# Attention inside a two-layer transformer kernel on one Trainium2 core: the maximum pass takes two heads at a time on two halves of TensorE's rows, with one VectorE reduction for both

## The chip, the core and the metric

The kernel runs on one core of one Trainium2 chip. The metric is the device time of one execution in microseconds (us). Five engines run their own instruction streams and meet at semaphores: TensorE (PE: matmuls, which write to PSUM, a memory of 8 banks of 512 fp32 columns on 128 partitions; PEld is its loading of the stationary operand), VectorE (DVE), ScalarE (ACT), GpSimd (POOL) and SyncE (SP, which issues most DMAs). TensorE's clock is granted at one of two levels, 1.2 or 2.4 GHz; the profile writes them as 0.5 and 1.0.

## What is computed

Two layers of attention and feed-forward on x of shape (1, 2048, 128). The change touches the first layer's attention alone: causal softmax attention with 16 heads of width 8.

```python
Q, K, V = (heads(WQ), heads(WK), heads(WV))
score = jnp.einsum('bhqd,bhkd->bhqk', Q, K) / jnp.sqrt(8)
score = score + mask
score = score - jnp.max(score, axis=-1, keepdims=True)
score = jnp.exp(score)
score = score / jnp.sum(score, axis=-1, keepdims=True)
out = jnp.einsum('bhqk,bhkd->bhqd', score, V)
```

The rest of the block is a projection, a convolution with nine small paths, a second block-local attention and a routed feed-forward of 8 experts.

## The kernel before, in words

**Operands.** Q and K are each split in three bf16 parts, so that bf16 products of parts add up to fp32 accuracy. The parts go to DRAM (`qk_parts_dram`, SP, L373) and come back as heads: in `KS` and `QS` each head has 9 pairs (part of K, part of Q) of 8 rows each, stacked on partitions 0 to 71, in a block of `ROWS` = 96. Rows 96 to 103 of the second pass hold ones (in K) and the maxima (in Q). Four heads form a group `g`; there are four groups, in two buffers `g % 2`. `RUNS` is the list of DMA pieces that make the stack: 8 DMAs for a group.

**Work items.** An item is (g, c): the 4 heads of group g and 512 queries (chunk c). Items are (0,0), (0,1), (0,2), (0,3) and then, for each further group, c = 3, 2, 1, 0.

**Two passes.** The *maximum pass* computes the scores with queries on partitions, to find each row's maximum. It is cut in *pieces* (it, qi, j, kc): 128 queries, one head j, up to 512 keys. `score_piece` issues one bf16 matmul of 96 rows (where the piece touches the diagonal also a 128x128 matmul `causal`, which adds the mask) into one of three PSUM banks, 3 + a % 3, and VectorE takes the maximum of that bank (`maxima`, L904). 640 pieces: 448 of 512 keys and 64 each of 384, 256 and 128. When all of an item's pieces are reduced, VectorE splits the maxima in two bf16 parts (`split_maxima`), TensorE turns them (`turn_maxima`, L1318, bank 6) and VectorE copies them into the rows of `QS` (`maxima_rows`, L922).

The *second pass* goes by *units* (it, kb): 4 heads, 128 keys, up to 512 queries; 160 units. For each unit TensorE issues four `scores` matmuls of 104 rows (banks 0 to 2 in turn), ScalarE takes exp of each (L672), and two units later TensorE issues `values`: four heads side by side on four 32-column groups of the array, fp32, into bank 7. At an item's end VectorE copies bank 7 out (`copy_item`, L931), TensorE turns it (`turn_output`, L1326, bank 6) and VectorE divides (`finish_item`).

**Order.** All engines are in order. Item 0's 16 pieces run first. Each later item's pieces are *hosted* by earlier units, spread so that an item is done 3 units before it is needed: 32 pieces in unit 0, then 6 a unit (5.33 from unit 9), 4 a unit from unit 21, 3 from unit 117, and none in the last seven. Inside a unit they stand between the four scores.

Of the kernel before, what the change touches and what calls it, by code (L numbers as in the profile page):

```python
# [28 lines left out]
def adaln_two_layers(  # L29
# [31 lines left out]
    with ctx:  # L61
# [158 lines left out]
        a_ready = sem("a_ready")  # L220
        a_maxed = sem("a_maxed")
        m_parts = sem("m_parts")
        m_turned = sem("m_turned")
        m_rows = sem("m_rows")
# [6 lines left out]
        o_turned = sem("o_turned")  # L231
        o_rden = sem("o_rden")
        o_normed = sem("o_normed")
# [79 lines left out]
        RUNS = ([(0, 3)] * 3, [(0, 3), (1, 2), (0, 1), (2, 1), (0, 2)])  # L313
        pairs = list(zip(*[[p for a, n in runs for p in range(a, a + n)] for runs in RUNS]))
        assert sorted(pairs) == [(k, q) for k in range(3) for q in range(3)] and DK * len(pairs) <= ROWS
        LOADS = sum(len(runs) for runs in RUNS)

# [13 lines left out]
        pieces = [(it, qi, j, kc) for it in range(ITEMS) for qi in range(CT) for j in range(HG)  # L331
                  for kc in range(items[it][1] + 1)]
        piece_end = [sum(CT * HG * (c + 1) for g, c in items[:it + 1]) for it in range(ITEMS)]
# [23 lines left out]
        turn_order = [('maxima', 0)] + [e for u in range(UNITS) for e in turns[u]] + [('output', ITEMS - 1)]  # L357
        assert all(len(f) < 2 for f in found.values())

# [4 lines left out]
        mps = ps[:, 6, :].bitcast(BF16)  # L364
# [6 lines left out]
        def _(sp):  # L371
# [36 lines left out]
            def load_heads(b, first, lo, hi, s):  # L408

                for k, dst in ((1, KS), (0, QS)):  # L410
                    at = 0
                    for a, n in RUNS[1 - k]:
                        src = qk_dram[k, first:first + HG, a:a + n, :, lo:hi].rearrange("j a d s -> (a d) j s")
                        load(dst[at:at + DK * n, b, :, lo:hi], src, s)
                        at += DK * n

            def load_ones(b):

                sp.wait_ge(heads_free[b], 1)
                for j in range(HG):  # L420
                    load(KS[ROWS + 2 * j:ROWS + 2 * j + 2, b, j, :], onerow[:, :], heads_loaded[b])
# [7 lines left out]
            load_heads(0, 0, 0, CW * (CH - 1), heads_loaded[0])  # L429
# [233 lines left out]


# [125 lines left out]
        def _(dve):  # L790
# [108 lines left out]
            def maxima(numbers):  # L899
                for a in numbers:  # L900
                    it, qi, j, kc = pieces[a]
                    w = CW if kc < items[it][1] else P * (qi + 1)
                    dve.wait_ge(a_ready, a + 1)
                    dve.tensor_reduce(tmax[:, it % 2, HG * qi + j, kc:kc + 1], ps[:, 3 + a % 3, 0:w],  # L904
                                      AX.X, ALU.max).then_inc(a_maxed, 1)

            def split_maxima(it):

                dve.wait_ge(a_maxed, piece_end[it])
# [8 lines left out]
            def maxima_rows(it):  # L918

                g, c = items[it]  # L920
                dve.wait_ge(m_turned, it + 1)
                dve.tensor_copy(QS[ROWS:ROWS + 2 * HG, g % 2, :, CW * c:CW * c + CW],  # L922
                                mps[ROWS:ROWS + 2 * HG, 0:CW].unsqueeze(1).to_broadcast([2 * HG, HG, CW]))\
                   .then_inc(m_rows, 1)
# [8 lines left out]
            def finish_item(it):  # L933

                g, c = items[it]
                dve.wait_ge(o_turned, it + 1)
                o4 = ps[:, 6, :].rearrange("p (t h c) -> p t h c", t=CT, h=HG)
                if it > 0:
                    dve.wait_ge(o_normed, it)
# [6 lines left out]
                   .then_inc(o_normed, 1)  # L946
# [286 lines left out]
        def _(pe):  # L1233
# [58 lines left out]

            def score_piece(a):

                it, qi, j, kc = pieces[a]
                g, c = items[it]
                w = CW if kc < c else P * (qi + 1)
                if a >= 3:
                    pe.wait_ge(a_maxed, a - 2)
                o = ps[:, 3 + a % 3, 0:w]  # L1300
                ins = mm(o, QS[0:ROWS, g % 2, j, P * (CT * c + qi):P * (CT * c + qi) + P],
                         KS[0:ROWS, g % 2, j, CW * kc:CW * kc + w], True, kc < c)
                if kc == c:
                    ins = mm(o[:, w - P:w], identb[:, :], causal[:, :], False, True)
                ins.then_inc(a_ready, 1)

            def bank6_read(what, it):

                before = turn_order.index((what, it)) - 1
                if before >= 0:  # L1310
                    last, n = turn_order[before]
                    pe.wait_ge(m_rows if last == 'maxima' else o_normed, n + 1)

            def turn_maxima(it):
                pe.wait_ge(m_parts, it + 1)
                bank6_read('maxima', it)
# [3 lines left out]
                ins.then_inc(m_turned, 1)  # L1320

            def turn_output(it):
                pe.wait_ge(o_copied, it + 1)
                bank6_read('output', it)
                for q in range(CT):
                    ins = pe.transpose(ps[:, 6, P * q:P * q + P], oT[:, it % 2, P * q:P * q + P], identf[:, :])  # L1326
                    if q == 0 and it % CH == CH - 1:
                        ins.then_inc(heads_free[items[it][0] % 2], 1)
                ins.then_inc(o_turned, 1)

            def scores(u, j):
# [5 lines left out]
                if n >= 3:  # L1337
                    pe.wait_ge(b_exped, n - 2)
                mm(ps[:, n % 3, off:CW], KS[0:ROWS + 2 * HG, g % 2, j, P * kb:P * kb + P],
                   QS[0:ROWS + 2 * HG, g % 2, j, CW * c + off:CW * c + CW]).then_inc(b_ready, 1)  # L1340
# [21 lines left out]
            for u, (it, kb) in enumerate(units):  # L1362
                g, c = items[it]
                if kb == 0:
                    pe.wait_ge(m_rows, it + 1)
# [3 lines left out]
                hs = hosted(u)  # L1369
                for j in range(HG):  # L1370
                    scores(u, j)
                    if j == 3 and u >= 2:
# [308 lines left out]
```

## Time and profile before

| | us |
|---|---|
| median of 3 runs | 832.29 (830.98 to 832.81) |
| span of the profiled execution | 831.3 |
| attention of the first layer, in that profile | from 54.1 to 522.7 |
| TensorE busy, whole span | 717.1 (86%) |
| VectorE busy | 601.5 (72%) |
| ScalarE busy | 435.9 (52%) |

The profiled execution's own time is not listed beside its span; the span is 1.0 us under the median. A busy TensorE is not TensorE at its peak: the end of a matmul is modelled with its way through the array, so rows of back-to-back matmuls overlap, and it is the distance from start to start that tells what one costs. All matmuls of one helper have the line L1235; they are told apart by their operands: `KS,QS` of 96 rows is a piece, `QS,KS` of 104 rows a score, `pT,Vg` the values.

### The profile page before, as it was taken

To read this page: it belongs to the slowest core of one execution; us is meant where nothing else is said; L and a number is where in the kernel's file an instruction comes from. 1 tells how busy PE (TensorE), PEld (TensorE's weight loads), DVE (VectorE), ACT (ScalarE), POOL (GpSimd) and SP (SyncE) were. 2 spreads that over 40 slices of the span, in tenths; PEclk is the share of its full clock that TensorE was granted. 3 is DMA by queue.
4 is the path that set the end of the run, shared out by engine and by line. 5 is a ranking of instruction groups with operands and counts; after the bars stand their busy time and mean duration, and the time that the engine had idled before them with its cause. 6 is when DMAs were issued, how large, how long until landed. Compare 5 with 4: busy or idle time off the path is not lost.

```text
span 831.3 us, 12185 instructions
## 1 busy us (share of the span) xinstructions
PE 717.1 (86%) x4454; PEld 353.2 (42%) x4454; DVE 601.5 (72%) x1377; ACT 435.9 (52%) x827; POOL 151.7 (18%) x204
## 2 busy tenths in 40 slices
PE   5639989999999999999999999599799999832990
PEld 3512322233334333343333333345567777721780
DVE  6639889988888999888996753648795676750333
ACT  2501446576776666666667777233355556301530
POOL 5700000100003111010110112201130003254442
PEclk9855699999999999999999999889899999955995
DMA  5669600000430002500000000500000000002105
GB/s 129 151 120 135 161 1 1 1 2 1 59 57 2 2 1 40 76 1 1 2 2 0 2 1 1 227 1 1 1 1 1 1 2 27 11 16 66 32 27 165
DMA packets 30223, 31.66 MB, mean 38 GB/s; under 512 B 3892, under 2 KB 26492, under 8 KB 29892
## 3 DMA queue, kind: packets, MB, share of 16 engines
q1 hardware_dynamic: 28372, 28.35, 15.9%
q0 software_dynamic: 1792, 2.54, 1.0%
q8 instruction: 35, 0.57, 0.3%
q14 instruction: 24, 0.20, 0.1%
HBM read 20.64 MB, written 11.12 MB: 38 GB/s over the span
## 4 chain that ended last, share of the span: by engine, by line
PE 69%; DVE 19%; DMA 4%; issue 3%; ACT 2%; SPq 2%; POOL 1%; POOLq 0%; DVEq 0%; ACTq 0%
PE ps L1235 66%; DVE tmax L904 8%; SPq L373 2%; DMA QS<-qk_parts_dram 2%; DVE stats L801 1%; DVE KS L1058 1%; POOL slot_in_dram L595 1%; DVE nrm L815 1%; DVE QS L922 1%; PE ps L1326 1%; DMA KS<-picked_dram 1%; ACT pT L672 1%; DVE mv L806 1%; PE ps L1595 1%; DVE pT L1006 0%
## 5 line engine op out<-in xcount | busy, mean ns | idle before, releaser
L904 DVE TENSOR_REDUCE tmax<-ps 128x1 f32<-128x512 f32 (+3 forms) x640 | 349.1, 603 | 69.7 <-PE ps L1235 67.3
L672 ACT ACTIVATE pT<-ps 128x512 f32<-128x512 f32 (+3 forms) x640 | 298.5, 537 | 187.0 <-PE ps L1235 184.6
L1235 PE MATMUL ps<-KS,QS 96*128 96x512 bf16 (+3 forms) x640 | 228.3, 370 | 27.6 <-DMA QS<-qk_parts_dram 18.2
L1235 PE MATMUL ps<-QS,KS 104*128 104x512 bf16 (+3 forms) x640 | 221.8, 354 | 3.3 <-ACT pT L672 1.6
L1235 PE MATMUL ps<-pT,Vg 128*32 128x512 f32 (+3 forms) x1280 | 151.3, 545 | 0.4 <-ACT pT L672 0.2
L1235 PEld LDWEIGHTS ps<-KS,QS 96*128 96x128 bf16 x640 | 63.5, 99 | 178.8 <-DVE tmax L904 132.2
L573 POOL TENSOR_SCALAR_AFFINE_SELECT pT<-pT 128x512 f32<-128x512 f32 x64 | 40.8, 637 | 418.5 <-ACT pT L672 418.5
L1235 PEld LDWEIGHTS ps<-QS,KS 104*128 104x128 bf16 x640 | 62.6, 99 | 72.1 <-ACT pT L672 32.0
L1235 PE MATMUL ps<-hT,pfold 128*128 128x512 f32 x128 | 60.1, 592 | 0.0
L743 ACT ACTIVATE KS<-ps 128x1024 f32<-128x1024 f32 x32 | 32.8, 1024 | 51.3 <-PE ps L1235 51.3
L1235 PE MATMUL ps<-causal,identb 128*128 128x128 bf16 x256 | 59.7, 234 | 0.0
L508 POOL TENSOR_TENSOR rstd<-ve,neghalf 128x4 f32<-128x4 f32 x20 | 20.5, 1024 | 156.7 <-DVE ve L810 156.7
L1235 PEld LDWEIGHTS ps<-pT,Vg 128*32 128x32 f32 x1280 | 25.5, 108 | 51.7 <-ACT pT L672 41.4
L1235 PE MATMUL ps<-KS 128*128 128x128 f32 x256 | 35.7, 282 | 5.7 <-DVE KS L1058 5.4
L1058 DVE SCALAR_TENSOR_TENSOR KS<-ps,KS 128x1024 f32<-128x1024 f32 x32 | 38.8, 1214 | 1.2 <-ACT KS L744 1.2
L1235 PEld LDWEIGHTS ps<-Vg,pT 128*128 128x128 f32 x256 | 33.4, 192 | 13.9 <-issue 13.2
L595 POOL DMA_INDIRECT slot_in_dram<-nrm,slot_w x32 | 31.4, 982 | 35.3 <-issue 20.1
L1066 DVE TENSOR_TENSOR pT<-ps,blockmask 128x512 f32<-128x512 f32 x32 | 22.1, 690 | 21.4 <-PE ps L1235 21.1
L1235 PEld LDWEIGHTS ps<-KS 128*128 128x128 f32 x256 | 31.1, 192 | 8.6 <-DVE KS L1058 8.6
L744 ACT ACTIVATE KS<-KS 128x1024 f32<-128x1024 f32 x32 | 33.8, 1057 | 1.0
L1235 PEld LDWEIGHTS ps<-causal,identb 128*128 128x128 bf16 x256 | 26.5, 103 | 13.0 <-issue 0.7
L1235 PE MATMUL ps<-Vg,pT 128*128 128x17 f32 x256 | 30.9, 253 | 0.0
(200 smaller groups left out, 671.8 us busy)
## 6 DMA issues: line engine op xcount, KB each, us to landing
QS<-in_L_ffn_w_dram SPq DMA_DIRECT2D x2, 2048.0 KB, 10.1
KS<-qk_parts_dram SPq DMA_DIRECT2D x9, 384.0 KB
qk_parts_dram<-shared SPq DMA_DIRECT2D x24, 128.0 KB, 2.5
picked_dram<-zeros SPq DMA_DIRECT2D x1, 2048.0 KB, 22.3
KS<-picked_dram SPq DMA_DIRECT2D x8, 256.0 KB, 4.7
QS<-qk_parts_dram SPq DMA_DIRECT2D x6, 256.0 KB
slot_in_dram<-zeros SPq DMA_DIRECT2D x1, 1320.0 KB, 17.1
QS<-qk_parts_dram SPq DMA_DIRECT2D x3, 384.0 KB
```

The lines of the kernel that those rows point to most:

```text
L373: sp.dma_start(dst, src).then_inc(s, 16)
L508: pool.tensor_tensor(rstd[:, k % 2, :], ve[:, k % 2, :], neghalf[:, :], ALU.pow).then_inc(rstd_ready, 1)
L573: pool.affine_select(out=pm, in_=pm, compare_op=ALU.is_ge, fill=0.0, base=0, pattern=[[0, HG], [1, P]], channel_multiplier=-1).then_inc(di ...
L595: pool.indirect_dma_start(slot_in[:, :], bass.IndirectOffsetOnAxis(ap=slot_w[:, k, i:i + 1], axis=0), nrm[:, i, :], None, bounds_check=SLO ...
L672: act.activation(pT[:, u % 3, j, off:CW], ps[:, n % 3, off:CW], ACT.Exp, scale=SCALE)\
L743: link(act.activation(eq_, ps[:, 2 + 2 * (n % 2):4 + 2 * (n % 2), :], ACT.Relu, scale=-1.0))
L744: act.activation(eq_, eq_, ACT.Exp, scale=-1.0).then_inc(f_exp, 1)
L801: ins = dve.bn_stats(stats[:, i, :], rows(i))
L904: dve.tensor_reduce(tmax[:, it % 2, HG * qi + j, kc:kc + 1], ps[:, 3 + a % 3, 0:w], AX.X, ALU.max).then_inc(a_maxed, 1)
L1058: dve.scalar_tensor_tensor(feat[:, n % 2, :, :], ps[:, 2 + 2 * (n % 2):4 + 2 * (n % 2), :], 1.0, expq[:, n % 2, :, :], ALU.add, ALU.max).t ...
L1066: dve.tensor_tensor(am[:, n % 2, :].rearrange("p (t q) -> p t q", t=CT), ps[:, 6, :].rearrange("p (t q) -> p t q", t=CT), blockmask[:, :]. ...
L1235: return pe.matmul(o, lhsT, rhs, start=start, stop=stop, skip_group_check=True)
```

## The change

Two heads, 2 pr and 2 pr + 1, form one piece of the maximum pass. The even head's first 8 pairs lie on partitions 0 to 63 (the ninth at 64 to 71, the maxima at 96), the odd head's on 64 to 127 (its ninth at 0 to 7, its maxima at 32). `score_piece` issues two matmuls of 64 rows, one on the lower and one on the upper half of the array's rows, into two neighbouring banks; the maximum pass so leaves out the ninth pair (the two lowest parts). VectorE reduces both banks in one instruction. The three banks and bank 6 become a ring of two bank pairs (3-4 and 5-6) that pieces, turned maxima and turned outputs take in one order; an entry waits until the entry two before it is read. Hosted pieces now stand in two blocks, after score 1 and after the values. A group is loaded by 18 DMAs of two heads each in place of 8 of four heads, and for the first group ScalarE issues the 10 of Q. Odd heads' scores run over 128 rows.

```diff
-        RUNS = ([(0, 3)] * 3, [(0, 3), (1, 2), (0, 1), (2, 1), (0, 2)])
+        RUNS = ([(0, 3), (0, 3), (0, 2), (2, 1)], [(0, 2), (0, 3), (1, 2), (0, 1), (2, 1)])
+        HALF = P // 2
+        LAST_ROW = (HALF, 0)
+        MAX_ROW = (ROWS, 32)
+        SCORE_ROWS = (ROWS + 2 * HG, P)
+        LOADS = 2 * sum(len(runs) for runs in RUNS)
...
+        def ring_bank(e):
+            return 3 + 2 * (ring[e] % 2)
...
-            load_heads(0, 0, 0, CW * (CH - 1), heads_loaded[0])
+            load_heads(0, 0, 0, CW * (CH - 1), heads_loaded[0], (1,))
...
+            for dst, src in head_loads(0, 0, 0, 0, CW * (CH - 1)):
+                act.dma_start(dst, src).then_inc(heads_loaded[0], 16)
...
-                    dve.wait_ge(a_ready, a + 1)
-                    dve.tensor_reduce(tmax[:, it % 2, HG * qi + j, kc:kc + 1], ps[:, 3 + a % 3, 0:w],
-                                      AX.X, ALU.max).then_inc(a_maxed, 1)
+                    at, bank = HG * qi + 2 * pr, ring_bank(('piece', a))
+                    dve.wait_ge(ring_filled, ring['piece', a] + 1)
+                    dve.tensor_reduce(tmax[:, it % 2, at:at + 2, kc], ps[:, bank:bank + 2, 0:w],
+                                      AX.X, ALU.max).then_inc(ring_free, 1)
...
+                both = rows.unsqueeze(1).to_broadcast([2 * HG, HG // 2, CW])
+                dve.tensor_copy(QS[MAX_ROW[0]:MAX_ROW[0] + 2 * HG, g % 2, 0:HG:2, CW * c:CW * c + CW], both)
+                dve.tensor_copy(QS[MAX_ROW[1]:MAX_ROW[1] + 2 * HG, g % 2, 1:HG:2, CW * c:CW * c + CW], both)\
+                   .then_inc(ring_free, 1)
...
+            def ring_turn(e):
+
+                if ring[e] >= 2:
+                    pe.wait_ge(ring_free, ring[e] - 1)
+                return ring_bank(e)
...
-                ins = mm(o, QS[0:ROWS, g % 2, j, P * (CT * c + qi):P * (CT * c + qi) + P],
-                         KS[0:ROWS, g % 2, j, CW * kc:CW * kc + w], True, kc < c)
+                for odd in range(2):
+                    j, rows = 2 * pr + odd, slice(HALF * odd, HALF * odd + HALF)
+                    ins = mm(ps[:, bank + odd, 0:w], QS[rows, g % 2, j, P * (CT * c + qi):P * (CT * c + qi) + P],
+                             KS[rows, g % 2, j, CW * kc:CW * kc + w], True, kc < c)
...
+                scores(u, 0)
+                scores(u, 1)
+                hosted_pieces(first_half(hs))
+                scores(u, 2)
+                scores(u, 3)
+                if u >= 2:
+                    for k in range(HG):
+                        values(u - 2, k)
+                hosted_pieces(second_half(hs))
```

TensorE's order in unit 56, the first of item (1,2), before. `QS,KS` is a score, `KS,QS` a piece, `pT,Vg` the values.

```order
L1235 MATMUL ps<-QS,KS 128x512 [waits b_exped,m_rows]
L1235 MATMUL ps<-KS,QS 128x512 [waits a_maxed]
L1235 MATMUL ps<-QS,KS 128x512 [waits b_exped]
L1235 MATMUL ps<-KS,QS 128x512 [waits a_maxed]
L1235 MATMUL ps<-causal,identb 128x128
L1235 MATMUL ps<-QS,KS 128x512 [waits b_exped]
L1235 MATMUL ps<-KS,QS 128x512 [waits a_maxed]
L1235 MATMUL ps<-QS,KS 128x512 [waits b_exped]
L1235 MATMUL ps<-pT,Vg 32x256 [waits diag_cut,b_exped]
L1235 MATMUL ps<-pT,Vg 32x256 x3
L1235 MATMUL ps<-KS,QS 128x512 [waits a_maxed]
L1235 MATMUL ps<-causal,identb 128x128
```

The same unit on TensorE after the change:

```order
L1272 MATMUL ps<-QS,KS 128x512 [waits b_exped,ring_free]
L1272 MATMUL ps<-QS,KS 128x512 [waits b_exped]
L1272 MATMUL ps<-KS,QS 128x512 [waits ring_free]
L1272 MATMUL ps<-KS,QS 128x512
L1272 MATMUL ps<-QS,KS 128x512 [waits b_exped] x2
L1272 MATMUL ps<-pT,Vg 32x256 [waits diag_cut,b_exped]
L1272 MATMUL ps<-pT,Vg 32x256 x3
L1272 MATMUL ps<-KS,QS 128x512 [waits ring_free]
L1272 MATMUL ps<-KS,QS 128x512
L1272 MATMUL ps<-causal,identb 128x128 x2
```

Four pieces between scores have become two pairs, one between scores 1 and 2 and one behind the values.

A turned output (`identf,shared`) on TensorE before; unit 58 ends with it:

```order
L1235 MATMUL ps<-KS,QS 128x256 [waits a_maxed]
L1235 MATMUL ps<-causal,identb 128x128
L1326 MATMUL ps<-identf,shared 128x128 [waits m_rows,o_copied]
L1326 MATMUL ps<-identf,shared 128x128 x3
L1235 MATMUL ps<-QS,KS 128x512 [waits b_exped]
L1235 MATMUL ps<-KS,QS 128x384 [waits a_maxed]
```

and after:

```order
L1272 MATMUL ps<-KS,QS 128x256
L1272 MATMUL ps<-causal,identb 128x128 x2
L1363 MATMUL ps<-identf,shared 128x128 [waits ring_free,o_copied]
L1363 MATMUL ps<-identf,shared 128x128 x3
L1272 MATMUL ps<-QS,KS 128x512 [waits b_exped] x2
L1272 MATMUL ps<-KS,QS 128x384 [waits ring_free]
```

The turned output is now an entry of the ring, so the next pair but one in the order of entries waits for what stood before it.

## Rows read from the trace of the kernel before

**Rows 1.** Page, part 2: busy tenths in 40 equal slices, and TensorE's granted clock

```profile
PE   5639989999999999999999999599799999832990
DVE  6639889988888999888996753648795676750333
PEclk9855699999999999999999999889899999955995
```

**Rows 2.** Page, part 4: the chain that ended last, by engine

```profile
PE 69%; DVE 19%; DMA 4%; issue 3%; ACT 2%; SPq 2%; POOL 1%; POOLq 0%; DVEq 0%; ACTq 0%
```

**Rows 3.** Stretches: us; busy (count) of PE, PEld, DVE, ACT, POOL; clock, DMA share, GB/s

```profile
63.80:97.40 33.60, 32.86 (x115) 10.44 (x116) 28.08 (x56) 7.75 (x18) 2.55 (x4) 0.50 0.96 174
97.40:157.40 60.00, 54.82 (x332) 16.61 (x330) 55.92 (x102) 35.83 (x67) 2.98 (x5) 1.00 0.01 2
157.40:416.90 259.50, 256.04 (x1734) 92.50 (x1733) 231.40 (x440) 176.54 (x380) 28.51 (x67) 1.00 0.13 19
416.90:513.50 96.60, 94.89 (x664) 34.50 (x663) 66.58 (x130) 72.73 (x160) 9.95 (x17) 1.00 0.00 1
```

**Rows 4.** The same, VectorE's maxima (L904) alone: busy (count), clock, DMA share, GB/s

```profile
63.80:97.40 33.60, 26.39 (x52) 0.50 0.96 174
97.40:157.40 60.00, 52.34 (x92) 1.00 0.01 2
157.40:416.90 259.50, 208.42 (x380) 1.00 0.13 19
```

**Rows 5.** Timeline of TensorE, end of a full unit: start us, us, instruction

```profile
222.12 0.38 PE L1235 MATMUL ps<-KS,QS 96*128 96x512 bf16 x1
222.34 0.38 PE L1235 MATMUL ps<-QS,KS 104*128 104x512 bf16 x1
222.65 1.06 PE L1235 MATMUL ps<-pT,Vg 128*32 128x512 f32 x8
223.65 0.39 PE L1235 MATMUL ps<-KS,QS 96*128 96x512 bf16 x1
```

**Rows 6.** Waits between 157.4 and 416.9: total us, times, longest

```profile
DVE tmax L904 <- PE ps L1235: 25.0, 55, 0.9
PE ps L1235 <- DVE tmax L904: 3.2, 10, 0.8
```

**Rows 7.** Timeline of TensorE after the attention: a matmul of 33 rows

```profile
545.19 0.59 PE L1235 MATMUL ps<-cT,w1s 128*96 128x512 f32 x1
545.71 1.05 PE L1235 MATMUL ps<-wo,shared 33*128 33x9 f32 x8
```

**Rows 8.** Timeline of TensorE at the lower clock

```profile
88.39 0.42 PE L1235 MATMUL ps<-QS,KS 104*128 104x256 bf16 x1
88.73 1.94 PE L1235 MATMUL ps<-pT,Vg 128*32 128x512 f32 x8
```

**Rows 9.** Groups by form: count, busy us, mean ns of one, idle before

```profile
L904 DVE TENSOR_REDUCE tmax<-ps 128x1 f32<-128x512 f32 x448 | 285.6, 682 | 31.7 <-PE ps L1235 29.8
L1058 DVE SCALAR_TENSOR_TENSOR KS<-ps,KS 128x1024 f32<-128x1024 f32 x32 | 38.8, 1214 | 1.2 <-ACT KS L744 1.2
L922 DVE COPY QS<-ps 8x2048 bf16<-8x2048 bf16 x16 | 19.7, 1230 | 5.0 <-PE ps L1318 4.7
L1235 PE MATMUL ps<-pT,Vg 128*32 128x512 f32 x896 | 120.2, 608 | 0.3 <-ACT pT L672 0.2 <-DVE shared L931 0.2
```

**Rows 10.** Timeline of VectorE: the 16 maxima of item 0

```profile
54.53 6.89 DVE L904 TENSOR_REDUCE tmax<-ps 128x1 f32<-128x128 f32 x16 [14.57 <-PE ps L1235]
```

**Rows 11.** Timeline at the attention's start: DMA issues, and the first piece

```profile
37.90 1.83 SPq L373 DMA_DIRECT2D QS<-qk_parts_dram  x5
54.12 0.27 PE L1235 MATMUL ps<-KS,QS 96*128 96x128 bf16 x1 [18.22 <-DMA QS<-qk_parts_dram]
```

**Rows 12.** Busy time in two stretches near the clock's rise

```profile
93.90:97.40 3.50, 3.50 (x17) 1.17 (x10) 1.91 (x4) 0.79 (x3) 0.64 (x1) 0.51 0.97 287
114.40:117.80 3.40, 2.37 (x14) 0.69 (x10) 3.01 (x8) 1.50 (x4) 0.64 (x1) 1.00 0.00 0
```

More of the change, by code:

```diff
@@ L330, in adaln_two_layers @@
         diag_no = {u: n for n, u in enumerate(u for u, (it, kb) in enumerate(units) if kb >= CT * items[it][1])}
-        pieces = [(it, qi, j, kc) for it in range(ITEMS) for qi in range(CT) for j in range(HG)
+        pieces = [(it, qi, pr, kc) for it in range(ITEMS) for qi in range(CT) for pr in range(HG // 2)
                   for kc in range(items[it][1] + 1)]
-        piece_end = [sum(CT * HG * (c + 1) for g, c in items[:it + 1]) for it in range(ITEMS)]
+        piece_end = [sum(CT * HG // 2 * (c + 1) for g, c in items[:it + 1]) for it in range(ITEMS)]
         LEAD = 3
@@ L356, in adaln_two_layers, with first_half, second_half @@
                  + [('maxima', it) for it in (found[u - 1] if u else [])] for u in range(UNITS)}
-        turn_order = [('maxima', 0)] + [e for u in range(UNITS) for e in turns[u]] + [('output', ITEMS - 1)]
         assert all(len(f) < 2 for f in found.values())
+        ring = {}
+        for e in ([('piece', a) for a in range(piece_end[0])] + [('maxima', 0)]
+                  + [e for u in range(UNITS) for e in [('piece', a) for a in hosted(u)] + turns[u]]
+                  + [('output', ITEMS - 1)]):
+            ring[e] = len(ring)
+        def ring_bank(e):
+            return 3 + 2 * (ring[e] % 2)
+        def first_half(hs):
+            return hs[:-(-len(hs) // 2)]
+        def second_half(hs):
+            return hs[-(-len(hs) // 2):]
         def pos_bank(t):
             return 0 if t < CH - 2 else 1
-        mps = ps[:, 6, :].bitcast(BF16)
         hps = ps[:, 7, :].bitcast(BF16)
@@ L406, in store_parts, with load_heads @@
                         load(qk_dram[k, :, a, :, CW * t:CW * t + CW], parts[:, a, k, t % 2, :], qk_stored[t % 2])
[L408 to L415, printed above, removed]
+            def load_heads(b, first, lo, hi, s, parts_of=(1, 0)):
+                for k in parts_of:
+                    for dst, src in head_loads(k, b, first, lo, hi):
+                        load(dst, src, s)
             def load_ones(b):
@@ L1364, in _, with hosted_pieces @@
                 if kb == 0:
-                    pe.wait_ge(m_rows, it + 1)
+                    pe.wait_ge(ring_free, ring['maxima', it] + 1)
                 if u == first_unit[CH * g]:
                     pe.wait_ge(vg_ready, g + 1)
[L1369 to L1372, printed above, removed]
-                        for k in range(HG):
-                            values(u - 2, k)
-                    for a in hs[-(-len(hs) * j // HG):-(-len(hs) * (j + 1) // HG)]:
+                def hosted_pieces(numbers):
+                    for a in numbers:
                         if a in piece_end[CH - 1::CH]:
@@ L1396, in turn_attn @@
                 ins.then_inc(at_turned, 1)
-            pe.wait_ge(o_normed, ITEMS)
+            pe.wait_ge(ring_free, len(ring))
             turn_attn(0)
```

78 lines of the change are left out of this document (41 added, 37 removed).

## The prediction, made before the changed kernel was run

> **What bounds the kernel now.** I read the page's busy shares first, then the chain, then the attention in stretches, then single rows. The slices show TensorE at nine tenths or more through the attention at the full clock, after a start at the lower one [rows 1]; the chain gives TensorE 69% and VectorE 19% of the span [rows 2]. The stretches tell them apart [rows 3]. From 63.8 to 97.4 (units 0 to 4) the clock is at 1.2 GHz, and VectorE is busy for 28.1 of 33.6 us. From 97.4 to 157.4 (to unit 20, where more pieces are hosted) VectorE is busy for 55.9 of 60.0 us: it is the bound. From 157.4 to 416.9 (units 21 to 116, four pieces a unit) TensorE is busy for 256.0 of 259.5 us; VectorE has 231.4, ScalarE 176.5. From there to 513.5 (units 117 to 152) TensorE has 94.9 of 96.6 us and VectorE 66.6. In the long stretch VectorE waits for TensorE 25.0 us and TensorE's matmuls for VectorE 3.2 us [rows 6]: TensorE's own stream is what has to get shorter, and VectorE is 10% behind it.
>
> What a matmul costs TensorE is the distance between starts [rows 5]: piece to score 0.22 us for 512 columns, which is 512 columns at 2.4 GHz (0.213) and some 0.005. A full score starts at 222.34 and would be through at 222.56, but the values start at 222.65: 0.09 us are lost when TensorE goes from the whole array to 32-column groups. The values take 1.00 us to the next start for 0.853 us of streaming (4 passes of 512 columns, four heads at once); some 0.05 of the rest is the spread of the eight instructions, so the way back costs about 0.10.
>
> **The change, part by part: TensorE.** A pair streams both heads at once where they overlap. A piece has 435 columns on average (448, 64, 64 and 64 pieces of 512, 384, 256 and 128), so a pair saves 0.181 + 0.005 = 0.186 us, less the lateness of the second half. That halves of rows overlap no row shows. The nearest are the values, whose four column groups do: four heads leave in 0.853 us of streaming, not 3.4 [rows 5]. The lateness I take as 0.01 us, the spread of the values' instructions (about 0.007 each), and as upper end 0.03.
>
> The Trainium skill, TensorE: Matmul & The Clock Gate, section "Why this matters for your kernels", gives 3.07 times for four tiles of 32 rows at 512 columns. By an estimate from that page, three further tiles cost 0.30 of a matmul, 0.02 us each; with it the 312 pairs hosted by units would cost 6 us in all where the row's figure gives 3.
>
> What pays for it is the change of tile shape. Before, a unit changes twice (to the values and back). After, the order is scores, pair, scores, values, pair, scores: five changes. Counted over the order of instructions, units 21 to 116 go from 210 changes to 493, units 117 to 159 add 85, units 0 to 20 add 84. Does a change to *rows* cost as much as one to columns? After the attention one stands alone: the fp32 matmul at 545.19 streams 2 x 0.213 us, to 545.62, and the one of 33 rows starts at 545.71 [rows 7]: 0.09 again. At the lower clock it is 88.39 + 0.213 = 88.60 against 88.73: 0.13 [rows 8]. I take 0.095. The bounds are 0 (two shapes that share their columns might need no gap) and 0.15 (a form whose stationary operand of 128 columns is exposed behind the gap).
>
> Units 21 to 116: 384 pieces become 192 pairs, saved 192 x (0.186 - 0.01) = 33.8 us; 283 more changes x 0.095 = 26.9 us. Net 6.9 us less. Nearly all that the halves give, the changes take.
>
> The Trainium skill, TensorEngine Tiling (Array Packing), sections "Theoretical Speedup" and "Key Properties", speaks of up to twice the speed at 64 rows or fewer, and of a drain when the mode changes. By the first alone the stretch would give 33.8 us, by both about what I have; the gap of rows 7 agrees with the second.
>
> **VectorE.** A reduction of 512 columns takes 682 ns [rows 9], and L1058's 1,024 columns 1,214 ns, so a further column costs 1.04 ns. In a run the rest overlaps in part: item 0's sixteen reductions (1,280 columns four times, 5.32 us) take 6.89 us [rows 10], so 0.09 to 0.10 us of each is overhead. A merged pair drops one such overhead. L1058 itself reads two banks in one instruction, 0.15 us under twice 682 ns. Per pair I take 0.09, upper end 0.15. Where VectorE is the bound (units 0 to 20: 144 pieces, 72 pairs [rows 4]) that is 6.5 us. Against it: the maxima's copy of 8x2048 takes 1.23 us [rows 9] and becomes two of half the size, about 0.15 more each of three times there; and with two entries in the ring in place of three a narrow pair is over before the next wide one has been streamed at the lower clock (0.43 us and its way against 0.37 us of reduction): about 2 us. Net 4 us less.
>
> In the long stretch 190 pairs take 17 us from VectorE's 231.4, so it stays behind TensorE; this hides the extra copies, and costs their 1.5 us if VectorE became the bound.
>
> **The ring.** A turned maximum or output is now an entry. The pair behind it needs the pair before it read. With a pair of 512 columns just issued, VectorE has it done at 0.21 + 0.17 (the way, as 0.38 of a row's 512 columns less 0.21) + 1.17 + 0.1 = 1.65 us; TensorE arrives, by way of turning (4 x 128 columns, 0.21), two scores (0.43) and three changes, at 0.95 to 1.17 us. So it waits 0.5 to 0.7 us. That happens where the pair before is wide: four maxima and one output of the 18 turns in units 21 to 116, together with small ones 4.0 us. Narrow pairs cost nothing. Behind TensorE then stand the scores, and ScalarE, whose 176.5 us leave it room. `copy_item` now stands behind a whole pair on VectorE; the next values wait for it, on average 0.2 us at 8 items: 1.6. Against these, the 3.2 us that TensorE waited for maxima before are mostly gone, since VectorE is less loaded. Net 2.3 us more in the long stretch.
>
> **Last units.** Units 117 to 159: 96 pieces, 48 pairs x 0.17 = 8.2 us saved; 85 changes x 0.095 = 8.1; a wait of 0.7 at a turned maximum, some 0.2 for narrow pairs. 1 us more.
>
> **The loads.** SP issues five DMAs in 1.83 us [rows 11], 0.37 each. K of the first group needs 8 issues in place of 3, Q's ten go by ScalarE, which is idle then; its price for an issue is not shown, so between nothing and 0.37 each. The last Q issue then comes at worst 1 us later than now, and the bytes are the same and keep the DMA engines busy: I add 0.5 us (0 to 1). If ScalarE's queue did not run beside SP's, it would be 3.7. The later groups' loads cost SP 3.7 us more each, long before they are needed.
>
> **Sum.** Units 21 to 116: -6.9 + 2.3 = -4.6; units 0 to 20: -4; last units +1; start +0.5. Together -7.1 us. The profile's span is 831.3, the median 832.3, 1.0 above it; from the median that gives **825 us**. From no change a measurement of this kernel can tell 0.2%, 1.7 us.
>
> **Rivals.**
>
> *Changes to row halves are cheap.* If two shapes with the same columns need no gap, the 452 further changes cost nothing in place of 43 us; VectorE then is the bound of the long stretch (214 of 259.5 us), which ends some 30 us shorter, not 40: about 795. Rows 7 speaks against it. Chance 6%.
>
> *Changes cost more (the other side).* Place: each way into a pair, with two stationary operands of 128 columns to load behind the gap. It decides at 0.11 us a change: there 283 x 0.11 = 31 us eat the long stretch's 33.8 less the waits. At 0.15 the 452 changes cost 25 us more than I took: 850. Rows 7 and 8 show less, but neither is a pair. Chance 14%.
>
> *The clock stays low.* In the stretch at 1.2 GHz TensorE is busy for 32.9 of 33.6 us and yet rises only at 97.2 [rows 3, 12]. The new stream has more gaps, which could delay the rise; in 114.4 to 117.8, busy for 2.37 of 3.4 us, the clock held [rows 12], and there the new stream has a third less matmul of pieces and could fall. At 1.2 GHz a full unit takes about 5 us (four scores and two pairs at 0.43, the values at 1.8, five changes at 0.13) against 2.7 at 2.4 GHz. If units 5 to 20 stay low, their stream is 83 us in place of the stretch's 60, +23: about 848. All the attention at 1.2 GHz would be beyond 1,050. A short fall costs 2 to 3 us. Chance 9% for 15 us or more.
>
> *No overlap of the halves.* All 312 hosted pairs cost twice their columns: +55, about 880. The values' overlap speaks against it. Chance 5%.
>
> *No measurable change*, within 830.6 to 834: the 7 us are the difference of terms of 34 and 27, so 0.02 us more a change is enough. Chance 14%.
>
> *The first heads land later*, +4: slower or equal, chance 3%.
>
> **How the numbers follow.** The forecast, faster by 2 to 17 us, has 49%; its own range is 815 to 830. With the cheap changes, faster has 55%; no change 14%; slower 31% (14 + 9 + 5 + 3). The range 812 to 850 leaves out the cheap changes (6), no overlap (5) and about half of the low clock (5).
>
> **What the profile after would show.** Two 64-row matmuls of a pair starting 0.01 to 0.03 us apart; 0.09 to 0.10 us between the end of a score's streaming and a pair, and again behind it; L904 320 times, 512-column pairs at about 1.21 us; VectorE's busy time down by some 30 us; units 21 to 116 in about 255 us with TensorE still busy throughout; single waits of 0.5 to 0.7 us for VectorE behind turned maxima. The forecast is wrong if the gap at a pair is over 0.11 us, if the second matmul starts a full length later, or if the granted clock is 0.5 well beyond 100 us.

## The result, and the profile after

The changed kernel takes 835.5 us (median, 834.5 to 836.1), the kernel before 831.9 in the same measurement: 1.005 times, with a 95% interval of 1.0038 to 1.0062. Forecast was 825, so the change moved the time the other way, though the range of 812 to 850 holds it. The profiled execution took 835.5 us, of which the span is 833.7.

The page of the changed kernel, parts 2 and 4: busy tenths and granted clock, and the chain by engine, which answer to [rows 1, 2].

```profile
PE   5626888999999989999989999689889999832991
DVE  6638989978878888888876753658795677750333
PEclk9855799999999999999999999889799999955996
...
PE 60%; DVE 22%; ACT 5%; issue 4%; DMA 4%; SPq 2%; POOL 1%; ACTq 0%; POOLq 0%; DVEq 0%
```

TensorE has 60% of the chain in place of 69, and VectorE and ScalarE have 22 and 5 in place of 19 and 2. TensorE is idle where it was not.

The same kernel's stretches, cut at the same units as [rows 3] (columns as there), and VectorE's maxima alone (now L939) in the third, as in [rows 4]:

```profile
63.80:92.20 28.40, 21.20 (x93) 5.45 (x94) 23.39 (x29) 5.68 (x14) 1.91 (x3) 0.50 0.88 130
92.20:153.20 61.00, 52.88 (x349) 14.65 (x352) 56.16 (x61) 34.41 (x70) 3.76 (x6) 0.97 0.15 42
153.20:417.00 263.80, 247.86 (x1704) 74.86 (x1730) 222.60 (x259) 174.83 (x381) 28.38 (x67) 1.00 0.13 19
417.00:513.50 96.50, 92.19 (x630) 28.01 (x639) 63.95 (x83) 70.74 (x153) 8.88 (x14) 0.98 0.00 1
...
153.20:417.00 263.80, 197.87 (x190) 1.00 0.13 19
```

Cut at the first exponential of each unit, units 0 to 20 went from 93.4 to 88.3 us, units 21 to 115 (the long stretch) from 259.5 to 263.7, and the rest of the attention, to the end of its last exponential, from 103.5 to 107.2. The long stretch was forecast 4.6 us shorter and is 4.1 longer, with TensorE idle for 16 us of it in place of 3.5. (The trace lacks 27 records of scores there: 1,704 matmuls beside 1,730 weight loads. Below, each is counted as streamed.)

A unit of the changed kernel on TensorE (timeline: start us, us, instruction), which answers to [rows 5]:

```profile
221.07 0.39 PE L1272 MATMUL ps<-KS,QS 64*128 64x512 bf16 x2
221.39 0.67 PE L1272 MATMUL ps<-QS,KS 104*128 104x512 bf16 x2
221.99 1.07 PE L1272 MATMUL ps<-pT,Vg 128*32 128x512 f32 x8
222.98 0.34 PE L1272 MATMUL ps<-KS,QS 64*128 64x384 bf16 x2
```

Both matmuls of a pair take 0.39 us together, as one did: they stream at once. From the pair's start to the score's are 0.32 us for 0.213 of streaming: 0.107 for the change of shape, a little over the 0.09 to 0.10 that was forecast for it.

What TensorE's matmuls waited for in the long stretch (total us, times, longest), as [rows 6]:

```profile
PE ps L1355 <- DVE tmax L939: 5.5, 9, 1.4
PE ps L1272 <- DVE tmax L939: 4.1, 12, 0.5
PE ps L1272 <- ACT pT L706: 2.9, 6, 0.5
```

L1355 are the turned maxima: all nine wait *before* they are turned, up to 1.4 us. The second row is mostly pairs behind turned entries. The third row names ScalarE, but see VectorE and the values at one of these places:

```profile
166.17 1.23 DVE L939 TENSOR_REDUCE tmax<-ps 128x2 f32<-128x1024 f32 x1
...
167.31 0.68 DVE L968 COPY shared<-ps 128x512 f32<-128x512 f32 x1
...
168.14 1.07 PE L1272 MATMUL ps<-pT,Vg 128*32 128x512 f32 x8 [0.55 <-ACT pT L706]
```

`copy_item` (L968) stands behind a 1.23 us reduction, and the values start 0.15 us after it ends.

A turned maximum, between the units' pairs (the same view, VectorE and TensorE):

```profile
154.31 0.22 DVE L945 TENSOR_REDUCE negm<-tmax 128x16 f32<-128x64 f32 x1
154.56 0.18 DVE L949 CAST mhl<-negm 128x16 bf16<-128x16 f32 x1
154.78 0.18 DVE L951 TENSOR_TENSOR mhl<-negm,mhl 128x16 bf16<-128x16 f32 x1
154.87 2.35 DVE L939 TENSOR_REDUCE tmax<-ps 128x2 f32<-128x1024 f32 x2
...
156.24 0.38 PE L1355 MATMUL ps<-identb,mhl 128*8 128x128 bf16 x4 [0.77 <-DVE tmax L939]
```

The maxima were split and ready at 154.96. TensorE turns them only at 156.24: the entry needs the bank pair two entries back, and its reduction is the first of the two that start at 154.87, behind the split. (An entry waits for the entry two before it, so the pair directly behind a turned entry, and not the next but one, waits for the pair ahead of it.)

One more wait is too short to have a row of its own. Here are the scores of the unit above with the exponentials (the weight loads show what released them):

```profile
220.53 0.61 PE L1272 MATMUL ps<-QS,KS 104*128 104x512 bf16 x2
...
221.01 1.57 ACT L706 ACTIVATE pT<-ps 128x512 f32<-128x512 f32 x3 [0.72 <-PE ps L1272]
...
221.38 0.10 PEld L1272 LDWEIGHTS ps<-QS,KS 104*128 104x128 bf16 x1 [0.23 <-issue]
...
221.66 0.10 PEld L1272 LDWEIGHTS ps<-QS,KS 128*128 128x128 bf16 x1 [0.18 <-ACT pT L706]
```

The first score starts at 220.53, its exponential at 221.01, and takes 0.52; the fourth score, which needs its bank, starts at 221.66, 0.13 later. That is a round of 1.13 us. Two scores, a pair and a score with their changes take 1.07. So the fourth score comes 0.06 us late, some 70 to 80 times in the long stretch.

From the distances between TensorE's starts the long stretch adds up so (us; streaming has in it the small gaps between matmuls of one shape, and the last two columns are what exceeds streaming and change, by what it stood before):

| kernel | total | streaming | changes of shape | waits for VectorE | fourth score |
|---|---|---|---|---|---|
| before | 259.2 | 232.2 | 208: 20.4 | 6.7 | 0 |
| changed | 263.4 | 195.6 | 487: 50.2 | 12.5 | 5.0 |
| difference | +4.2 | -36.6 | +29.8 | +5.8 | +5.0 |
| forecast | -4.6 | -33.8 | +26.9 | +2.3 | 0 |

### The profile page after: what moved, and what is told of

It reads as the page before. It is cut to its first block, busy times and chain, and to the rows that moved or that the text cites. A ratio compares the mean times of both kernels' runs of the same rounds, so it can differ in the third digit from the quotient of the medians.

```text
span 833.7 us, 11890 instructions
## 1 busy us (share of the span) xinstructions
PE 695.6 (83%) x4411; PEld 322.3 (39%) x4454; DVE 585.5 (70%) x1073; ACT 430.6 (52%) x827; POOL 151.8 (18%) x204
## 4 chain that ended last, share of the span: by engine, by line
PE 60%; DVE 22%; ACT 5%; issue 4%; DMA 4%; SPq 2%; POOL 1%; ACTq 0%; POOLq 0%; DVEq 0%
PE ps L1272 58%; DVE tmax L939 12%; ACT pT L706 4%; SPq L403 2%; DMA QS<-qk_parts_dram 2%; DVE KS L1095 1%; DVE stats L835 1%; POOL slot_in_dram L623 1%; DVE nrm L849 1%; DMA KS<-picked_dram 1%; DVE mv L840 1%; PE ps L1363 1%; ACTq L697 0%; DVE QS L960 0%; PE ps L1355 0%
## 5 line engine op out<-in xcount | busy, mean ns | idle before, releaser
L706 ACT ACTIVATE pT<-ps 128x512 f32<-128x512 f32 (+3 forms) x640 | 293.2, 536 | 195.3 <-PE ps L1272 194.5
L939 DVE TENSOR_REDUCE tmax<-ps 128x2 f32<-128x1024 f32 (+3 forms) x320 | 329.5, 1061 | 87.2 <-PE ps L1272 84.5
L1272 PE MATMUL ps<-QS,KS 104*128 104x512 bf16 (+7 forms) x597 | 173.2, 356 | 3.8 <-ACT pT L706 2.1
L1272 PE MATMUL ps<-KS,QS 64*128 64x512 bf16 (+3 forms) x640 | 119.2, 373 | 38.9 <-DMA QS<-qk_parts_dram 17.3
L601 POOL TENSOR_SCALAR_AFFINE_SELECT pT<-pT 128x512 f32<-128x512 f32 x64 | 40.7, 637 | 420.4 <-ACT pT L706 420.4
L1272 PEld LDWEIGHTS ps<-KS,QS 64*128 64x128 bf16 x640 | 30.9, 93 | 195.1 <-DVE tmax L939 101.1
L1272 PEld LDWEIGHTS ps<-QS,KS 104*128 104x128 bf16 (+1 forms) x640 | 51.7, 98 | 82.1 <-ACT pT L706 44.2
L777 ACT ACTIVATE KS<-ps 128x1024 f32<-128x1024 f32 x32 | 32.8, 1024 | 51.3 <-PE ps L1272 51.3
L536 POOL TENSOR_TENSOR rstd<-ve,neghalf 128x4 f32<-128x4 f32 x20 | 20.5, 1024 | 156.5 <-DVE ve L844 156.5
L1272 PE MATMUL ps<-causal,identb 128*128 128x128 bf16 x256 | 38.6, 236 | 0.0
L778 ACT ACTIVATE KS<-KS 128x1024 f32<-128x1024 f32 x32 | 33.8, 1057 | 1.0
L645 POOL DMA_INDIRECT picked_dram<-shared,to_row x24 | 22.9, 953 | 33.9 <-DVE shared L1257 30.8
```

The source lines that it names most:

```text
L536: pool.tensor_tensor(rstd[:, k % 2, :], ve[:, k % 2, :], neghalf[:, :], ALU.pow).then_inc(rstd_ready, 1)
L601: pool.affine_select(out=pm, in_=pm, compare_op=ALU.is_ge, fill=0.0, base=0, pattern=[[0, HG], [1, P]], channel_multiplier=-1).then_inc(di ...
L645: pool.indirect_dma_start(picked[:, :], bass.IndirectOffsetOnAxis(ap=to_row[0:m, e, n:n + 1], axis=0), eo[0:m, e % 2, n, :], None, bounds_ ...
L706: act.activation(pT[:, u % 3, j, off:CW], ps[:, n % 3, off:CW], ACT.Exp, scale=SCALE)\
L777: link(act.activation(eq_, ps[:, 2 + 2 * (n % 2):4 + 2 * (n % 2), :], ACT.Relu, scale=-1.0))
L778: act.activation(eq_, eq_, ACT.Exp, scale=-1.0).then_inc(f_exp, 1)
```

## The experiments

**My theory**: halves of rows with their changes of shape are a small gain, as forecast, and the loss is in waits: TensorE for VectorE at the turned maxima and at the copy of an output, and the fourth score for ScalarE, because the scores now stand two and two. **The rival**: the changes of shape made it slower, and the waits are only where TensorE's slack shows; one taken away comes back elsewhere.

### Waits one by one

`turn_later` turns the maxima one unit later:

```diff
-                 + [('maxima', it) for it in (found[u - 1] if u else [])] for u in range(UNITS)}
+                 + [('maxima', it) for it in (found[u - 2] if u > 1 else [])] for u in range(UNITS)}
```

> The maxima are turned one unit later; nothing else is changed. Theory of the waits (the changed kernel is slower because TensorE waits for VectorE where the ring is entered): before the turned maxima TensorE waited 6.2 us in nine places of units 21 to 116 and 1.5 us once behind them, since VectorE does the three small instructions that split the maxima (0.65 us) ahead of a pair's reduction that the turn waits for. One unit later the split is long done, so some 6 to 8 us go: 828 to 830 us. Rival, the shape changes alone made it slower: the wait is then only the place where TensorE's slack shows, comes back at the next pair, and the time stays at 835.

`copy_between` puts the copy between a unit's two reductions:

```diff
-                maxima(hosted(u))
+                maxima(first_half(hosted(u)))
                 if kb == 1 and it > 0:
                     copy_item(it - 1)
+                maxima(second_half(hosted(u)))
```

> The copy of an item's output stands between a unit's two pairs on VectorE, in place of behind both. Theory of the waits: the first values of an item waited 0.63 us for that copy, six times in units 21 to 116 and about three times around them; they no longer wait, and the second pair's reduction, 0.68 us later, is hidden where its bank pair is wanted only a unit later: 4 to 5.5 us less, about 830.5. Rival: the reduction put off makes the next entry of the ring wait as long, and the time stays at 835.

`both_waits` has both edits.

> Both edits: maxima turned one unit later, and the output's copy between the pairs. Theory of the waits: the two add up, about 11 us less than the changed kernel, 823 to 826, which is less than before the change (832). Rival, shape changes alone: 835. If the two waits hide each other, the time is that of the better one alone.

Measured: `turn_later` 832.9 us, 1.0016 of before (1.0007 to 1.0026); `copy_between` 833.5, 1.0026 (1.0013 to 1.0039); `both_waits` 827.4, 0.994 (0.9926 to 0.9953). Each alone gives 2.0 to 2.6 us, less than half of what I expected; together they give 8.1, where I expected some 11, and beat the kernel before by 4. Waits of matmuls in the long stretch, first of `turn_later`, then of `both_waits`:

```profile
PE ps L1272 <- DVE tmax L939: 3.8, 9, 1.0
PE ps L1272 <- ACT pT L706: 2.9, 6, 0.6
PE ps L1355 <- DVE tmax L939: 1.5, 4, 0.4
PE ps L1272 <- DVE shared L968: 1.1, 1, 1.1
```

```profile
PE ps L1273 <- DVE tmax L939: 3.5, 7, 1.0
PE ps L1356 <- DVE tmax L939: 1.9, 4, 0.8
PE ps L1273 <- ACT pT L706: 0.2, 1, 0.2
```

```profile
151.40:410.20 258.80, 252.85 (x1731) 74.63 (x1730) 221.68 (x259) 174.99 (x381) 28.28 (x66) 1.00 0.14 19
```

With both, the long stretch takes 258.8 us, 4.9 less than in the changed kernel; the listed waits fall from 12.5 to 5.6. So the rival is wrong in its main point: waits can be taken away, and the kernel with all its changes of shape is then the faster one. It is right in part: with the maxima later, three units of the stretch turn an output and a maximum one behind the other, and 1.6 us of the second row's 1.9 are lost there. The fourth score is as late as before, 4.8 us in the stretch, and this kernel wins all the same. More than the waits' sum is in it: in the profiles of the changed kernel and of each edit alone the clock falls to 0.50 for short stretches, with both edits it doesn't (below).

### What the halves of rows are worth

`whole_rows` keeps pairs, ring, merged maximum and order, and streams both matmuls over 96 rows of the whole array, both on the even head's data (the odd head's maxima are left out):

```diff
-                    j, rows = 2 * pr + odd, slice(HALF * odd, HALF * odd + HALF)
+                    j, rows = 2 * pr, slice(0, ROWS)
```

> The changed kernel with both matmuls of a pair over 96 rows of the whole array, both on the even head's data (the odd head's maxima are replaced by the even one's). No change of shape at a pair, and no overlap. Ring of two bank pairs, merged maximum and grouped scores stay. By the price of 0.10 us a change and 0.18 us saved by a pair's overlap it gives 45 us back and takes 57: 12 us more, about 847, if the waits stay; with TensorE slower, waits of VectorE hide more of it: 840 to 847. If changes cost 0.13 us or more, it is no slower than the changed kernel.

It takes 851.8 us, 1.0232 of before (1.0213 to 1.0251), so halves of rows are worth 16.3 us to the changed kernel. In units 21 to 115 it is 271.1 against 263.4 us: streaming 231.5 (+35.9; 29 missing score records are counted in, as above), 208 changes for 21.1 (-29.1), waits 18.6 (+1.1). Row halves less their changes give 6.8 us there; forecast were 6.9. The other 8 us lie mostly in units 0 to 20 (95.4 us against 88.3), where my 12 had too little. By an estimate up to 3 us of these 7 are the clock's: its rise is at 94.5 us in place of 92.2, and a later fall lasts 6.8 us in place of 3.4.

Two kernels in which VectorE is never late: it reads 64 columns of each bank, and the maxima of the others are left out.

```diff
-                    dve.tensor_reduce(tmax[:, it % 2, at:at + 2, kc], ps[:, bank:bank + 2, 0:w],
+                    dve.tensor_reduce(tmax[:, it % 2, at:at + 2, kc], ps[:, bank:bank + 2, 0:64],
```

> The changed kernel with VectorE reading only 64 columns of each bank of a pair (the maxima of the other columns are left out), so that VectorE is never late and what is left is TensorE's own stream. By my account of the trace, waits for VectorE are some 12 us in units 21 to 116, 13 in units 0 to 20 and 3 in the rest: about 808 us if ScalarE doesn't take over as the bound. It is to be held against the kernel before with the same cut. Streaming of pairs less shape changes (0.10 us each) says that the changed kernel is then the faster by 57 - 46 = 11 us, less the scores' regrouping (some 6 us): 5 us. If a change cost 0.15 us or more, it would be the slower one even then.

> The kernel before with VectorE reading 64 columns of each piece (other columns' maxima are left out). VectorE waits there were 4 us in units 21 to 116 and some 13 in units 0 to 20: about 814 us. See the changed kernel with the same cut.

`short_max` takes 796.8 us, 0.9579 of before (0.9565 to 0.9593), `short_max_before` 798.4, 0.9601 (0.9583 to 0.9619). Both came out far under what I expected: in units 0 to 20 they save 22 and 23 us where I had counted 13, as the clock, too, is up from 67 us on. What counts is their difference, 1.6 us, not 5, and that is small beside the spread of single runs (795.8 to 796.9 against 796.4 to 800.5): that the changed kernel is the faster one here is likely, not certain. It is no longer the slower one by 3.6 us. Their long stretches:

```profile
128.90:380.40 251.50, 247.19 (x1704) 74.90 (x1730) 81.43 (x260) 174.39 (x381) 28.25 (x66) 1.00 0.14 20
```

```profile
133.50:386.50 253.00, 252.98 (x1733) 93.54 (x1732) 105.07 (x440) 176.06 (x380) 28.25 (x66) 1.00 0.13 20
```

With VectorE out of the way TensorE of before is idle for nothing (252.98 of 253.0 us), and the changed kernel is 1.5 us shorter, near the 6.8 for the halves less 5.9 that its fourth scores wait, measured as above. It also says what VectorE costs each: 259.5 - 253.0 = 6.5 us before, 263.7 - 251.5 = 12.2 after.

### The grouping of the scores

`before_grouped` is the kernel before with the changed kernel's order; `short_grouped_before` is the same with 64 columns read.

```diff
+                half = -(-len(hs) // 2)
...
-                    for a in hs[-(-len(hs) * j // HG):-(-len(hs) * (j + 1) // HG)]:
+                    for a in (hs[:half] if j == 1 else hs[half:] if j == 3 else ()):
```

> The kernel before, with only the order changed to that of the changed kernel: two scores, half of the unit's pieces, two scores, the values, the other half. In the changed kernel the fourth score waited 0.06 us for the exponential of the first in 69 units of 96 (4.4 us), which is not there before. If the grouping does it, this kernel loses 4 to 6 us of 832; pieces back to back can also wait more for VectorE, since three banks then take two pieces in a row. If the grouping costs nothing, it stays at 832.

> The kernel before, with VectorE reading 64 columns of each piece (other columns' maxima are left out) and with the scores grouped two and two as in the changed kernel. Held against the same without the grouping (798.4 us) it prices the grouping where VectorE is not late: the fourth score waits for the first one's exponential, 0.04 to 0.06 us in each full unit, 4 to 8 us: about 804. If grouping cost nothing but VectorE's lateness, 798.

`before_grouped` takes 848.0 us, 1.0198 of before (1.0183 to 1.0213): 16 us for an order alone, three times what I expected. Its waits in the long stretch are 20 us in place of 6.7, since two pieces then enter a ring of three behind each other; the fourth score is 2.3 us of them. The changed kernel has another ring, so the 16 us are not its price. `short_grouped_before` takes 807.0, 0.9712 (0.9696 to 0.9727), against 798.4 without the grouping, 8.6 us more. A unit's last two scores there, and the load that shows what the fourth waits for:

```profile
197.33 0.64 PE L1235 MATMUL ps<-QS,KS 104*128 104x512 bf16 x2
197.58 0.10 PEld L1235 LDWEIGHTS ps<-QS,KS 104*128 104x128 bf16 x1 [0.37 <-ACT pT L672]
```

By the trace the fourth score's wait is 5.5 us in units 21 to 115 and 4.5 in units 116 to 152, 0 in both without the grouping. So where VectorE isn't late, the order alone costs about what the whole change was forecast to bring (7 us). No run takes the fourth score's wait alone out of the changed kernel: what that would bring there, with VectorE close behind, stays open.

### Fewer changes of shape

`pairs_together` (on `turn_later`) and `short_together` (on `short_max`) put a unit's pairs in one place, and the fourth score is far enough from the first:

```diff
-                hosted_pieces(first_half(hs))
+                hosted_pieces(hs)
                 scores(u, 2)
...
-                hosted_pieces(second_half(hs))
```

> Maxima turned one unit later, and all pairs of a unit behind its second score, so that a unit with two pairs changes tile shape four times in place of five (about 140 units, 0.10 us each: 14 us). The pairs stand back to back, so the second of a unit has its bank pair only when VectorE has read the one of the unit before: a unit takes 2.65 us and two reductions 2.45 us, so a wait of 0 to 0.3 us a unit. Theory of the waits: against the kernel with the maxima turned later alone, between 14 us less (no wait) and 10 more; I expect about 5 less. A price of 0.10 us a change is borne out if TensorE's gaps fall by 0.10 a unit where it doesn't wait.

> The changed kernel with VectorE reading 64 columns of each bank of a pair (the other columns' maxima are left out), and all pairs of a unit behind its second score. By the order of instructions that takes the changes of tile shape from 753 to 622. VectorE is late nowhere, so it prices a change: at 0.10 us it gives 13 us, and the fourth score's wait for the first one's exponential (0.06 us in some 90 units, 5.5 us), which two pairs between the scores cover, goes too: 797 less 18, about 779. If a change costs next to nothing and only that wait goes, 791.

`pairs_together` takes 834.5 us, 1.0034 of before (1.0021 to 1.0047), 1.6 more than `turn_later`. `short_together` takes 793.3, 0.9538 (0.9521 to 0.9556), 3.5 less than `short_max`, not 18. In the long stretch of `short_together` the trace shows what I expected, changes down from 487 to 411 (50.2 to 40.7 us) and the fourth score's 5.9 us gone, and a new wait of 9.5 us that I did not:

```profile
209.03 0.70 DVE L959 COPY QS<-ps 8x1024 bf16<-8x1024 bf16 x1 [1.36 <-PE ps L1355]
209.47 0.39 PE L1272 MATMUL ps<-KS,QS 64*128 64x512 bf16 x2
209.74 0.69 DVE L960 COPY QS<-ps 8x1024 bf16<-8x1024 bf16 x1
...
210.50 0.23 PE L1272 MATMUL ps<-KS,QS 64*128 64x128 bf16 x2 [0.64 <-DVE QS L960]
```

The second pair behind a turned maximum needs its banks, and VectorE holds them for two copies, 1.4 us: a ring wait that no shortened reduction takes away. (I had also counted each unit with two pairs as one change fewer; where the first of the two has the mask's whole-array matmuls behind it, pairs in one place make one change more.) In `pairs_together`, the waits of matmuls in the long stretch:

```profile
PE ps L1272 <- DVE QS L960: 7.0, 9, 1.0
PE ps L1272 <- DVE tmax L939: 5.4, 16, 0.7
```

That stretch is 257.1 us, 6.1 less than with `turn_later`; but units 0 to 20 take 95.5 in place of 86.1. Three pairs in one place hand VectorE its work in lumps there, and the clock rises for good only at 96.8 us, in `turn_later` at 86.7; how much of the 9.4 us is which stays open.

### Two tries for a better version

`all_waits` adds to `both_waits`: outputs turned one unit later too, and from unit 117 on a unit's pairs together.

```diff
-        turns = {u: [('output', it) for it in range(ITEMS - 1) if first_unit[it + 1] + 2 == u]
+        turns = {u: [('output', it) for it in range(ITEMS - 1) if first_unit[it + 1] + 3 == u]
...
+            cut = -(-len(hs) // 2) if u < 117 else len(hs)
```

> Maxima turned one unit later, outputs turned one unit later too (so no unit turns both: four units did with the first edit alone, and TensorE waited 1.8 us there), the copy of an output between the two pairs, and from unit 117 on, where every other unit has one pair, a unit's pairs together (12 changes of shape fewer, 1.2 us). If waits are what is left, 2 to 3.5 us under the 827.4 of the kernel with both edits: about 824.5.

`where_free` adds instead pairs together in 37 chosen units:

```diff
+            free = u > 20 and 0 < kb < CT * items[it][1] and not turns[u] and not turns[u - 1]
+            cut = len(hs) if free else -(-len(hs) // 2)
```

> The kernel with both edits (827.4 us: maxima turned one unit later, the output's copy between the pairs), and a unit's pairs together where VectorE has room: from unit 21 on, in units that are neither the first nor on the diagonal, with nothing turned in them or in the unit ahead: 37 units with two pairs. With all pairs together the waits stood in the other units (at the diagonal, where a unit is short for TensorE, and behind turned maxima). In each of the 37 a change of shape (0.10) and the fourth score's wait (0.06) go: 5.9 us less, about 821.5. If the waits for VectorE come wherever the pairs stand together, 825 to 828.

They take 827.4 (0.9958 of before, 0.9945 to 0.9972) and 828.1 us (0.9963, 0.9949 to 0.9977): no gain over `both_waits`. Waits of matmuls in the long stretch of `where_free`:

```profile
PE ps L1274 <- DVE tmax L939: 8.5, 20, 1.0
PE ps L1357 <- DVE tmax L939: 1.9, 4, 0.8
PE ps L1274 <- DVE shared L968: 1.1, 3, 0.4
```

Against `both_waits` the fourth score and the changes cost 3 us less, and VectorE's reductions are waited for 8.5 us in place of 3.5. Here the rival's rule holds: with VectorE at 222 of 259 us in bursts, what TensorE gains by arriving sooner it spends waiting. (Of the 37 units 27 have one change fewer, and 10, where the first of the two pairs carries the mask, one more: 17 changes fewer in all.) In `all_waits` the pair of turns lost its wait, the reductions' went from 3.5 to 6.4 us, and its profile has two short stretches at the lower clock that the other has not. `both_waits` stays the best.

## Why the prediction failed, step by step

- **Streaming of pairs**, forecast -33.8 us in the long stretch: -36.6, some of it smaller gaps between matmuls (streaming alone is 34.9 less). The second half was forecast 0.01 us late; two take 0.39 us where one took 0.38. The Trainium skill, TensorE: Matmul & The Clock Gate, section "Why this matters for your kernels", has the starts of matmuls in distinct row groups, 32 rows each there, within 4 ns. This trace agrees for halves of 64 rows: the two of a pair start 3 to 4 ns apart.
- **Changes of shape**, forecast 283 more at 0.095: 279 more, and 50.2 / 487 = 0.103 each. The step was right and its size 3 us too small. The Trainium skill, TensorEngine Tiling (Array Packing), "Key Properties", says that a change of mode drains the engine; the gap of 0.10 us at each change agrees with it. The rival by which changes cost more did not come true: it needed 0.11. The two terms together were forecast at -6.9 and are -6.8.
- **The merged maximum** takes 1.22 us at 1,024 columns, forecast 1.21. The saving of 0.09 us a pair was too high: L939's 190 take 197.9 us where 380 took 208.4, 0.055 a pair, and with the split copies (0.70 and 0.69 in place of 1.23) VectorE's busy time falls by 16 us, not 30.
- **The ring**, forecast +2.3 us: the step that failed first. I had the wait *behind* a turned maximum (up to 0.5 us measured, 0.5 to 0.7 forecast) and missed the one *ahead* of it: the split stands before the reduction that frees its banks, and a reduction is now twice as long. By TensorE's starts, the nine turned maxima wait 6.2 us where I had nothing. The copy I put at 0.2 us on average over eight items; it is 0.62 us at five of them, twice what I had. The other terms held or were too careful: pairs behind turned entries wait 2.8 us in place of 4.0, and the old waits are indeed mostly gone (6.1 us before, by starts, and 0.9 after). Measured in all +5.8.
- **"Behind TensorE then stand the scores, and ScalarE, whose 176.5 us leave it room"**: the step that failed most. It speaks of ScalarE's load, and what counts is its round trip through three score banks, 1.13 us, against 1.07 between a unit's first and fourth score. Forecast 0; 5.0 us more in units 21 to 115, and 2.5 more behind them (5.3 us, of which the kernel before has 2.8 too, in its last seven units, where no piece stands between the scores). This size is read from the trace; that the order causes such a wait is what `short_grouped_before` shows.
- **Units 0 to 20**, forecast -4, came to -5.0, partly by luck: the clock rises at 92.2 in place of 97.4, which I had not forecast and no run explains.
- **Last units**, forecast +1, came to +3.7: streaming and changes as forecast (-8.6 and +9.5; forecast -8.2 and +8.1), the fourth score 2.5 more, the other waits about the same.
- **The loads**, forecast +0.5: the first exponential comes 0.4 us later.

Grouping and ring together make 8.5 of the 8.7 us by which the long stretch was missed, and grouping most of the last units' 2.7. The rival on the other side that I gave most chance was a price; what came was a latency that I had worked out for one ring and not for the other.

## What to carry to other kernels

When an order of instructions changes, work out for every ring in it the round trip (start, way, the other engine's instruction, way back) against the distance at which its own stream comes back to the bank: an engine at two thirds of load can still make each round 0.06 us late. When instructions are merged, the other engine's work comes in fewer and longer steps, so look for everything queued behind one step, ahead of the new wait as well as behind it. And gaps between tile shapes should be counted before the columns that they save: here 30 us against 37.

## What the runs showed of the hardware

Short falls of the clock. The changed kernel, stretches around the first of two (columns as in [rows 3]; the clock is the third number from the end):

```profile
116.10:119.50 3.40, 2.08 (x19) 0.67 (x18) 3.29 (x5) 1.27 (x4) 0.00 (x0) 1.00 0.00 0
119.50:122.90 3.40, 3.40 (x24) 0.68 (x16) 2.42 (x3) 0.94 (x5) 1.00 (x2) 0.50 0.00 0
122.90:126.30 3.40, 3.25 (x27) 1.04 (x24) 2.63 (x4) 2.10 (x4) 0.28 (x1) 1.00 0.00 0
```

The other falls at 423.3, behind a wait of 1.43 us at a turned maximum that ends at 422.47. In these 3.4 us TensorE ran at 1.2 GHz in place of 2.4, so each costs up to 1.7 us, less than the 2 to 3 us that the prediction gave a short fall. `turn_later` and `copy_between` have such stretches at 308.6 and 421.2, and at 309.9 and 419.1 (this last one for 6.8 us), and `all_waits` two; `both_waits`, `pairs_together` and `where_free` have none between the clock's rise and the attention's end.

The two edits together give 3.5 us more than the sum of each alone, and the falls would account for it. From the first exponential to the last the attention takes 459.2 us in the changed kernel, 456.7 in `turn_later`, 457.7 in `copy_between` and 450.3 in `both_waits`. By an estimate that takes 1.7 us off for each 3.4 us of a fall, these are 455.8, 453.3, 452.6 and 450.3: the edits give 2.5 and 3.2 us, and together 5.5. But each is one profile, and over the seven runs of the changed kernel the mean granted clock lies between 0.911 and 0.918 while the time, 834.5 to 836.1, doesn't follow it. So it stays open how much of the 3.5 us is the clock, and also whether the waits bring the falls about: in the kernel before TensorE was busy for 2.37 of 3.4 us and the clock held [rows 12], here for 2.08 and 1.84 and it fell. If they do, a wait of TensorE costs more than its length, which neither the forecast nor my expectations had.
